# Local attention of two layers: query norms moved into the softmax scale, values as weights, four score banks in turn

### What does this kernel compute?

```python
h = shift_token(x)
q, k, v = jnp.split(h @ wqkv, 3, axis=-1)          # each to heads: (b, 8, n, 64)
q = l2norm(q) * qs                                 # l2norm: t / clip(norm(t), 1e-12)
k = l2norm(k) * ksc
q, k = rotary_xpos(q, k)
# windows of 64 tokens; each looks at itself and the one before it
sim = jnp.einsum('bhwid,bhwjd->bhwij', bq, bk)     # bq holds a factor of 8
sim = jnp.where(mask, -jnp.finfo(sim.dtype).max, sim)
attn = jax.nn.softmax(sim, axis=-1)
out = jnp.einsum('bhwij,bhwjd->bhwid', attn, bv)
x = x + out @ wo
```

### Which lines change?

The keys are still scaled by their inverse norms, but the queries are not: their norms are turned (`turn_norms`) so that each query's factor lies on its partition, and it enters as the scale of the exponential; the bias is the maximum times that factor. The exponential also sums (`accum_out`), and GpSimd divides the probabilities by that sum before they are turned. The values become the weights of the value product and the turned probabilities its moving side, so that the output arrives already turned. A half tile's scores go to bank H % 4. The squares of four query units go through one group of products into 32 rows each. The shifted value copies are made by DMA. The input split, the value projections and the output product of neighbouring sequences are interleaved with the tiles, and the loop over sequences is unrolled. The constants grow by the selection columns.

The diff, cut to its core; the removed code is in the listing above.

```diff
-VF = HF * (DF + 1)
+VF = HF * DF
...
+    NK = NU // 2
+    NH2 = 2 * NI
+    RP = 3
+    blocks, zsel, sel8 = dc[:, 0:P], dc[:, P:P + 32], dc[:, P + 32:P + 40]
+    head_mask = dc[:, P:P + 2]
...
+        ms = sqk[:, :, :].rearrange("q e (c n) -> q e c n", n=QT)
...
+        def unit(u):
+            n = u % NU
+            return n // 8, n % 2, n % 8 // 2
+        def slot(H):
+            return H // 2 % NI, H % 2
...
+            @block.sync
+            def _(sp):
+                for b in range(NB):
+                    for j in range(2):
...
+                        sp.dma_start(v_mid[WIN:P, t0:t0 + 4, :], v[0:WIN, t0:t0 + 4, :]).then_inc(mid_in[j], 16)
+                        sp.dma_start(v_mid[0:WIN, t0 + 1:t1 + 1, :], v[WIN:P, t0:t1, :]).then_inc(mid_in[j], 16)
...
+                def squares_q(b, j):
...
+                        last = nc.tensor.matmul(bank[6][32 * r:32 * r + 32, :], zsel, sqq[:, r, :], start=True, stop=True)
+                    last.then_inc(qn_mm, 1)
...
+                def turn_norms(b, j):
...
+                    for i in range(4):
+                        last = nc.tensor.matmul(bank[7][:, i * HF:(i + 1) * HF], qn[:, 1, i * QT:(i + 1) * QT], sel8,
+                                                start=True, stop=True)
+                    last.then_inc(qt_mm, 1)
...
+                def scores(H):
...
+                    pe.wait_ge(qm_done, H + 1)
+                    if H % NH2 >= 4:
+                        pe.wait_ge(max_done, 4 * H - 12)
+                    else:
+                        pe.wait_ge(sq_done, NU * b + NU)
+                        pe.wait_ge(turned_done, NU * b + NU)
                     for r in range(4):
+                        c0 = i * QT + hf * WIN
+                        last = nc.tensor.matmul(bank[H % 4][:, r * KW:(r + 1) * KW], qm[H % 2][:, r, :], k[:, r, c0:c0 + KW],
+                                                start=True, stop=True)
+                    last.then_inc(s_done, 1)
...
+                def turn(H):
...
+                    for p in range(2):
+                        pe.wait_ge(pn_done, 2 * H + p + 1)
+                        for c in (2 * p, 2 * p + 1):
+                            last = turn_block(bank[4 + hf], c, pr[:, H % RP, c, :])
                     last.then_inc(t_done, 1)
...
+                def values(H):
...
                     for r in range(4):
+                        for z in range(2):
+                            hd, c0 = 2 * r + z, r * QT + z * WIN
+                            last = nc.tensor.matmul(
+                                bank[6 + g % 2][z * WIN:(z + 1) * WIN, r * QT + hf * WIN:r * QT + (hf + 1) * WIN],
+                                (v if hf else v_mid)[:, i, hd * DF:(hd + 1) * DF], prT[:, hf, c0:c0 + WIN],
+                                start=True, stop=True)
+                    last.then_inc(av_done, 1)
...
+                            project(NU * b + n + 1)
+                        if n % 2 == 1:
+                            squares_k(NU * b + n)
+                        if n == 8:
+                            squares_q(b, 0)
+                        if n == 12:
+                            turn_norms(b, 0)
+                    squares_q(b, 1)
+                    h0 = NH2 * b
+                    scores(h0)
+                    scores(h0 + 1)
+                    turn_norms(b, 1)
+                    for H in range(h0, h0 + NH2):
+                        if H + 2 < h0 + NH2:
+                            scores(H + 2)
+                        turn(H)
+                        if H > h0:
+                            values(H - 1)
+                    if b + 1 < NB:
+                        output(b, 0)
+                        value_product(b + 1, 0)
+                        values(h0 + NH2 - 1)
+                        for t in range(1, 6):
+                            value_product(b + 1, t)
+                        output(b, 1)
+                        for t in range(6, NI):
+                            value_product(b + 1, t)
+                    else:
+                        values(h0 + NH2 - 1)
+                        output(b, 0)
+                        output(b, 1)
...
+                def exponential(H, c):
+                    i, hf = slot(H)
+                    act.wait_ge(bias_done, H + 1)
+                    if H >= 2:
+                        act.wait_ge(rs_done, 2 * H - 2)
+                    if H % NH2 >= RP:
+                        act.wait_ge(t_done, H - RP + 1)
+                    nc.scalar.activation(pr[:, H % RP, c, :], ms[:, H % 2, c, :], ACT.Exp, bias=nb[:, H % 2, c:c + 1],
+                                         scale=rnq[:, i, hf, c:c + 1], accum_out=den[:, H % 2, c:c + 1]
+                                         ).then_inc(exp_done, 1)
...
+                    nc.vector.scalar_tensor_tensor(out=k[:, r, WIN + j * TILE:WIN + (j + 1) * TILE], in0=rn[:, ku % 2, :],
+                                                   scalar=NORM_CAP, in1=tsum[:, ku % 4, :], op0=ALU.min, op1=ALU.mult
+                                                   ).then_inc(k_done, 1)
...
+                def maximum(H, c):
+                    i, hf = slot(H)
+                    if c == 0:
+                        dve.wait_ge(s_done, H + 1)
+                    if H >= 2:
+                        dve.wait_ge(exp_done, 4 * H - 7 + c)
+                    nc.vector.tensor_tensor_reduce(ms[:, H % 2, c, :], bank[H % 4][:, c * KW:(c + 1) * KW],
+                                                   masks[:, 0 if i == 0 and hf == 0 else 1, :], 1.0, -3e38, ALU.add, ALU.max,
+                                                   mx[:, H % 2, c:c + 1]).then_inc(max_done, 1)
+                def bias(H):
+                    i, hf = slot(H)
+                    if H % NI == 0:
+                        dve.wait_ge(rnq_done, H // NI + 1)
+                    dve.wait_ge(max_done, 4 * H + 4)
+                    nc.vector.scalar_tensor_tensor(out=nb[:, H % 2, :], in0=mx[:, H % 2, :], scalar=-1.0,
+                                                   in1=rnq[:, i, hf, :], op0=ALU.mult, op1=ALU.mult
+                                                   ).then_inc(bias_done, 1)
+                def inverse_sum(H, p):
+                    dve.wait_ge(exp_done, 4 * H + 2 * p + 2)
+                    if H >= 2:
+                        dve.wait_ge(pn_done, 2 * H - 3 + p)
+                    nc.vector.reciprocal(rs[:, H % 2, 2 * p:2 * p + 2], den[:, H % 2, 2 * p:2 * p + 2]).then_inc(rs_done, 1)
+                def evacuate(H):
+                    dve.wait_ge(t_done, H + 1)
+                    if H % NH2 >= 2:
+                        dve.wait_ge(av_done, H - 1)
+                    nc.vector.tensor_copy(prT[:, 1, :], bank[5][:, :]).then_inc(ev_done[1], 1)
...
+                    for H in range(h0, h0 + NH2):
+                        if H + 2 < h0 + NH2:
+                            for c in range(4):
+                                maximum(H + 2, c)
+                            bias(H + 2)
+                        if H + 1 < h0 + NH2:
+                            inverse_sum(H + 1, 0)
+                            inverse_sum(H + 1, 1)
+                        if H % 2 == 1:
+                            evacuate(H)
+                        elif b + 1 < NB and 6 <= H - h0 < 14:
+                            split(b + 1, (H - h0 - 6) // 4, (H - h0 - 6) // 2 % 2)
...
+                def divide(H, p):
+                    part = pr[:, H % RP, 2 * p:2 * p + 2, :]
+                    pool.wait_ge(rs_done, 2 * H + p + 1)
+                    nc.gpsimd.tensor_tensor(part, part, rs[:, H % 2, 2 * p:2 * p + 2].unsqueeze(2).to_broadcast([P, 2, QT]),
+                                            ALU.mult).then_inc(pn_done, 1)
...
+                def mask_queries(H):
...
+                    if H >= 2:
+                        pool.wait_ge(s_done, H - 1)
                     nc.gpsimd.tensor_tensor(
+                        qm[H % 2][:, :, :].rearrange("q r (z n) -> q r z n", z=2),
+                        q[:, :, i * QT + hf * WIN:i * QT + (hf + 1) * WIN].unsqueeze(2).to_broadcast([P, 4, 2, WIN]),
...
+                    mask_queries(h0)
+                    mask_queries(h0 + 1)
+                    for H in range(h0, h0 + NH2):
+                        if H + 2 < h0 + NH2:
+                            mask_queries(H + 2)
+                        divide(H, 0)
+                        divide(H, 1)
```

More of the change, by code:

```diff
@@ L1523, in local_attention @@
         y_done = m.sem("y_done")
[L1524 to L1536, removed]
@@ L1539, in _, with project @@
             @block.tensor
             def _(pe):
[L1541 to L1556, removed]
+                def project(u):
+                    b, n = divmod(u, NU)
+                    j, z, r = unit(u)
+                    if n < 2 and b > 0:
+                        pe.wait_ge(y_done, 2 * (b - 1) + n + 1)
+                    if n >= 2:
+                        pe.wait_ge(sq_done, u - 1)
```

(170 more changed lines are left out.)

391 lines of the change are left out of this document (147 added, 244 removed).

### What does the profiler show before the change?

How to read it: one execution, slowest core, us unless ns; L and a number is a source line. 1 busy time by engine, 2 the same in 40 slices (tenths; PEclk the granted TensorE clock), 3 DMA queues, 4 the chain that set the end, 5 groups by cost and what they waited for, 6 DMA issues and landing times. The chain is left out here.

```text
span 2711.9 us, 44296 instructions
## 1 busy us (share of the span) xinstructions
PE 2234.9 (82%) x12012; PEld 1421.4 (52%) x12012; DVE 2003.6 (74%) x5078; ACT 1294.4 (48%) x2291; POOL 952.1 (35%) x744
## 2 busy tenths in 40 slices
PE   7968787769999975999985877887876888888877
PEld 3322232247777733777743646564632556565633
DVE  4558888658888855888848878777735878787844
ACT  4234553436666631444444554545453635454544
POOL 0059999520000033444424352525200515252400
PEclk9879999969999986999997999899997989898999
DMA  1022222221211035222010000000000000000000
GB/s 57 2 94 93 93 93 94 93 65 32 63 32 63 1 110 180 48 49 54 23 59 9 1 0 0 0 0 0 0 24 8 1 1 0 0 0 0 0 0 31
DMA packets 40583, 100.21 MB, mean 37 GB/s; under 512 B 4072, under 2 KB 13056, under 8 KB 39488
## 3 DMA queue, kind: packets, MB, share of 16 engines
q1 hardware_dynamic: 40416, 98.28, 11.4%
HBM read 82.67 MB, written 16.12 MB: 36 GB/s over the span
## 5 line engine op out<-in xcount | busy, mean ns | idle before, releaser
L572 DVE TENSOR_TENSOR_SCAN ms_st<-ms_ring,ms_inp 128x1024 f32<-128x1024 f32 x128 | 289.4, 2283 | 49.0 <-POOL ms_inp L539 34.7
L607 PE MATMUL ms_p_y<-ms_st,k_consts 128*128 128x512 f32 x512 | 260.0, 636 | 76.7 <-DVE ms_st L572 76.5
L539 POOL TENSOR_TENSOR ms_inp<-ms_w,ms_Bb 128x1024 f32<-128x1024 f32 x128 | 296.3, 2367 | 8.6 <-DVE ms_st L572 8.6
L1856 POOL TENSOR_TENSOR at_oT<-at_oT 128x512 f32<-128x512 f32 x128 | 164.7, 1287 | 337.3 <-DVE at_oT L1726 337.2
L1680 ACT ACTIVATE at_ss<-at_ms,at_nmx 128x128 f32<-128x128 f32 x512 | 169.1, 391 | 226.0 <-DVE at_nmx L1788 225.9
L835 ACT ACTIVATE mo_hid<-mo_p_up,b_gw 128x512 f32<-128x512 f32 x256 | 169.3, 692 | 133.5 <-PE mo_p_up L82 132.8
L1842 POOL TENSOR_TENSOR at_lns<-at_q,d_dc 128x512 f32<-128x512 f32 x128 | 136.5, 1069 | 261.4 <-PE at_bank L1571 258.6
L82 PE MATMUL at_bank<-at_sh_hi,d_qk_w_hi 128*128 128x512 f32 x256 | 142.8, 558 | 94.6 <-DVE at_sh_lo L75 84.0
L607 PEld LDWEIGHTS ms_p_y<-ms_st,k_consts 128*128 128x128 f32 x512 | 92.0, 196 | 244.0 <-DVE ms_st L572 169.2
L506 ACT ACTIVATE ms_ring<-a_delta 128x1024 f32<-128x1024 f32 x128 | 131.5, 1028 | 184.1 <-DVE ms_st L572 175.0
L1319 ACT ACTIVATE ba_pT<-ba_p_t 128x512 f32<-128x512 f32 x240 | 133.0, 595 | 163.2 <-PE ba_p_t L1203 161.3
(11 more groups left out here) (242 smaller groups left out, 5378.3 us busy)
## 6 DMA issues: line engine op xcount, KB each, us to landing
ms_Bb<-B_scratch SPq DMA_DIRECT2D x16, 2048.0 KB
mo_wb<-w_scratch SPq DMA_DIRECT2D x8, 2048.0 KB
qk_scratch<-rq_hi SPq DMA_DIRECT2D x32, 256.0 KB, 4.4
c_kst<-qk_scratch SPq DMA_DIRECT2D x16, 416.0 KB
c_qx<-qk_scratch SPq DMA_DIRECT2D x64, 104.0 KB
bw_w_full<-in_W SPq DMA_DIRECT2D x2, 2048.0 KB
qk_scratch<-rq_lo SPq DMA_DIRECT2D x16, 256.0 KB, 4.5
k_x<-in_xT SPq DMA_DIRECT2D x1, 2048.0 KB, 8.7
```

The lines of the kernel that those rows point to most:

```text
L539: nc.gpsimd.tensor_tensor(inp[:, at % NI, :], w[:, c, :], Bb[:, q % 2, i, :], ALU.mult).then_inc(inp_done, 1)
L572: nc.vector.tensor_tensor_scan(st[:, at % NT, :], ring[place(b, k) % ND][:, :], inp[:, at % NI, :], 0.0, ALU.mult, ALU.add).then_inc(st_do ...
L607: last = nc.tensor.matmul(p_y[:, c, a, :], ident, st[:, at % NT, a * TILE:(a + 1) * TILE], start=False, stop=n == NS - 1)
L1856: nc.gpsimd.tensor_tensor(tsum[:, n % 4, :], turned[:, n % 2, 0, :], turned[:, n % 2, 1, :], ALU.add).then_inc(sum_done, 1)
```

### How long did it take before?

| what | before |
|---|---|
| time, median of 3 runs (lowest to highest) | 2709.51 us (2697.6 to 2711.75) |
| the profiled execution's own time | 2713.57 us |
| its span | 2711.9 us |
| TensorE (PE) busy | 2234.9 us, 82% |
| VectorE (DVE) busy | 2003.6 us, 74% |
| ScalarE (ACT) busy | 1294.4 us, 48% |
| GpSimd (POOL) busy | 952.1 us, 35% |
| granted TensorE clock, mean | 0.921 |

### Did it help?

The kernel now needs 10.1% less time.

The changed kernel took 2437.67 us (median of 4 runs, 2432.88 to 2438.2) against 2710.57 us of the kernel before in the same comparison: a ratio of 0.8993, with a 95% interval of 0.8962 to 0.9023. That is 273 us less. The forecast was 2520 us (2455 to 2610), so the direction was right and the gain was larger than the range allowed.

What follows compares the result with a forecast made beforehand. VectorE was taken to bound the tiles, TensorE to follow. Savings per sequence of 7 (tiles), 5 (projections), 9 (split) and 3 us (copies, value projections) make 24, times eight 192: 2709.5 - 192 is about 2518; predicted 2520 us, 2455 to 2610.

Steps and rivals of the forecast that it cites:

- That VectorE limits the tiles and is relieved: Attention tiles: VectorE sets the pace at 7.0 us a tile; the change takes output division and its reciprocals off it.
- What is left on VectorE: Attention tiles: VectorE keeps the maxima and a copy, some 4.5 us a tile.
- A half tile's values take 1.14 us now; I put them at 1.5. That makes about 6.1 us a tile, and saves 7 us a sequence: Value products on TensorE in the tiles: double in number at half the columns, so 1.5 us a half tile.
- TensorE should set the pace: Attention tiles after the change: TensorE becomes the limit at about 6.1 us a tile, VectorE having some 4.5 us.
- Projections, 5 us a sequence: Query and key projections: one of two norm products regrouped, VectorE loses the norm bound; 4.5 us a pair, 5 us saved.
- The split hides, 9 us: Start of a sequence's projections: the input split hides under the tiles of the sequence before, saving 9 us a sequence.
- the value copies and projections give 3 us: Between the stages: value copies leave VectorE and value projections overlap the tail, saving 3 us a sequence.
- The 44.5 us of idle time: Start of the projections: TensorE idles 44.5 us in four sequences, waiting for the split of the input.
- The other side: Attention half tiles: longer chain, GpSimd waiting in order, little overlap; 5.5 us each, 2830 us; chance of slower 0.04.

### Why was the prediction right in direction and too small?

**The main cause.** Before, VectorE set the pace of the tiles, above all with the division of the outputs: 8 reciprocals and 8 products over 64 partitions from PSUM in each tile of 7.0 us. The change takes that off VectorE, and the tiles' stage went from 59.0 to 44.3 us a sequence, 118 of the 273 us. With this load alone given back, without any use, the kernel took 2586 us, and the tiles 62 us a sequence. The four score banks, which the description names, are no part of it: with two banks the changed kernel took 2439 us, its usual time, on the chip of the 2586. The other 155 us lie in the seams, the stretches between the stages (108 us, the larger part from the value copies taken off VectorE) and in the projections (47 us).

**That VectorE limits the tiles and is relieved: right.** It was 87% busy in them and is about 70% busy now. If VectorE makes the same division of the probabilities that GpSimd makes now, the kernel takes 2469 us; but only the tiles that also hold a part of the next input's split become longer (6.0 to 7.4 us), the others stay at 4.9 us. So in a tile's own work the new form of the division alone is relief enough, and GpSimd's part pays where the split shares VectorE. What is left on VectorE was put at 4.5 us a tile; the changed kernel has 3.4 us.

**"A half tile's values take 1.14 us now; I put them at 1.5. That makes about 6.1 us a tile, and saves 7 us a sequence": the step that failed.** The values take 0.69 us a half tile, a tile 4.8 to 5.2 us, and the stage shrank by 14.7 us a sequence. TensorE is busy for 93% of a tile of 4.97 us, 4.6 us; with 1.5 us in place of 0.69 twice a tile that would be 6.2 us, an estimate that gives the forecast tile back, so it is this price that was wrong and not the rest of TensorE's sum. Times eight, the 7.7 us more are 62 of the 80 us by which the sum of the forecast, 2518 us, lies above 2438; the projections (0.9 us a sequence more than forecast) and the seams between the stages (1.5 us) make the rest. Double the number of products at half the columns each was taken as more work; it is less, for two reasons. Written one half after the other, the 16 instructions take 0.97 us, already below the 1.14 us of the 8 before: eight products with 64 moving columns stream 512, four with 130 streamed 520. And neighbours that write partitions 0 to 63 and 64 to 127 in turn overlap, which gives 0.69 us; with the same products written one half after the other the kernel took 2457 us. The Trainium skill, TensorEngine Tiling (Array Packing), Key Properties, states that "different tiles can execute LdWeights and Matmul in parallel", and under Performance Considerations it names the swap of stationary and moving side with column tiling for a right side of at most 64 columns; a head's values have 64. The trace agrees as to the overlap; the speedup of up to two times that its Theoretical Speedup gives for 64 came out here as 0.97 to 0.69 us, 1.4 times.

**"TensorE should set the pace": half right.** In the tiles ScalarE is 95% busy and TensorE 93%. ScalarE's eight exponentials and two copies start 0.48 us apart, which makes 4.8 us a tile, the 4.78 us at which the tiles without a part of the split follow each other; TensorE has 4.6 us. So ScalarE, which the forecast did not price, sets the pace by a little. With the values at 0.97 us a half tile, the tiles without a part of the split became 5.0 us, and TensorE, 96% busy there beside ScalarE's 92%, set it.

**Projections, 5 us a sequence: right in size** (5.9). No run tried this part alone, and some of it may be the clock: TensorE was granted 0.92 to 0.96 in this stage before and 1.00 after. The four groups of the queries' norms run beside each other: the 8 instructions of their products into 32 rows each take 1.07 us, where the 2 of one product into 128 rows take 1.02 us.

**The split hides, 9 us, and the value copies and projections give 3 us: the sum was near (12 against 13.5), the shares were not, so the near sum is luck.** The 44.5 us of idle time that I spread over four sequences hold 27.7 us ahead of the layer's first projection, which is the stage's start and no seam. TensorE's timeline of the kernel before, first at the layer's start, then at a seam:

```profile
1450.44 0.80 PE L82 MATMUL at_bank<-at_sh_hi,d_qk_w_hi 128*128 128x512 f32 x1 [27.73 <-DVE at_sh_lo L75]
```

```profile
1579.48 0.80 PE L82 MATMUL at_bank<-at_sh_hi,d_qk_w_hi 128*128 128x512 f32 x1 [5.63 <-DVE at_sh_lo L75]
```

Each seam had 5.6 us, not 11. With the split and the value projections put back behind the output, the kernel took 2455 us, 16 us above those 2439, 2.7 us a seam. In that kernel TensorE waits 1.9 us for the split and not 5.6, because VectorE begins it right behind the addition to `y`. In the kernel before, VectorE first stood idle for some 3.2 us, with nothing in the profile that it waited for, where the loop over the sequences ended:

```profile
1840.37 0.43 DVE L70 CAST at_sh_hi<-d_sh 128x512 fp32r x1 [3.17 <-issue]
```

So unrolling that loop is likely worth 3.7 us a seam, about 22 us in six seams, an estimate from these waits; no run put the loop back. The copies of the values were the largest part: put back on VectorE they cost 57 us, 7 us a sequence. What then remains of the seams' 108 us, some 13 us, was not tried alone.

The split is also not quite free where it stands now: its tiles are 4.95 to 5.2 us apart and those without it 4.78.

**The other side** (a longer chain with little overlap, 5.5 us a half tile, 2830 us) did not come: a half tile takes 2.5 us, so the longer chain overlaps.

### What carries over to other kernels?

When one engine sets the pace of a loop, price what is left by each engine's instructions at their spacing in the trace, and take the engine that is next: here two stood within 0.2 us a tile of each other. Look at the tiles one by one before a mean is read: a busy share of 95% was made of tiles of 4.9 and of 7 us, and only the latter, with other work in them, were held up. If a product's result is to be turned afterwards, making the small side the weights gives it turned already, and products that write different halves of the partitions in turn are cheaper than their count: here 0.69 us for sixteen instructions against 1.14 us for eight. An idle sum over a stretch is divided by its occurrences only after the longest one has been looked at.

### What did the runs show of the hardware?

A value product of 64 weight columns by 64 moving columns (two instructions in float32) starts every 0.12 us if it writes the same half as its neighbour and every 0.09 us if the halves alternate, worked out from 8 products in 0.97 us and in 0.69 us. Four products of 32 weight columns each by 512 moving ones took 1.07 us together, as long as one of 128 columns.

An exponential of 128x128 that takes a factor per partition and gives its sum starts 0.48 us after the one before it, with a read of the sum of 0.19 us partly under the next. Before, with neither, the spacing was 0.29 us (four of 0.40 us in 1.28 us). No run parts the sum from the factor.

VectorE's copies of 64x512 took 1.15 us when they began while a GpSimd operation ran, and 0.42 us when none did. The timeline of the kernel with the copies on VectorE:

```profile
1482.51 1.49 POOL L1981 TENSOR_TENSOR at_lns<-at_q,d_dc 128x512 f32<-128x512 f32 x1
...
1483.12 1.15 DVE L1859 COPY at_v_mid<-at_v 64x512 f32<-64x512 f32 x1
1483.95 1.22 POOL L1981 TENSOR_TENSOR at_sqq<-at_q,d_dc 128x512 f32<-128x512 f32 x1
...
1484.30 1.15 DVE L1861 COPY at_v_mid<-at_v 64x512 f32<-64x512 f32 x1
...
1485.48 0.42 DVE L1859 COPY at_v_mid<-at_v 64x512 f32<-64x512 f32 x1
```

The Trainium skill, GPSIMD Engine Reference, Specifications, says that GpSimd's SBUF interfaces are shared with VectorE; the trace agrees, with 1.15 against 0.42 us.
